# Attention layer with quantised feed-forward on eight cores: q's weights fetched behind the sixth tile's rows, residual and result of the down projection on ScalarE's queue

**Trace summary.** How to read it: one execution, slowest core, us unless ns; L and a number is a source line. 1 busy time by engine, 2 the same in 40 slices (tenths; PEclk the granted TensorE clock), 3 DMA queues, 4 the chain that set the end, 5 groups by cost and what they waited for, 6 DMA issues and landing times.

```text
span 1682.7 us, 25105 instructions; the slowest of 8 cores (1677.1 to 1682.7 us)
## 1 busy us (share of the span) xinstructions
PE 1574.8 (94%) x8937; PEld 793.0 (47%) x9108; DVE 602.4 (36%) x1137; ACT 444.9 (26%) x729; POOL 141.6 (8%) x293
## 2 busy tenths in 40 slices
PE   3589999989989999999999999999999999999996
PEld 2345544455655665444444444444444444444442
DVE  5555536543343334542222222222222222332412
ACT  3454425667776762211000000000000000000000
POOL 1000003212222220000000000000000000211201
PEclk9789999999999999999999999999999999999998
DMA  8842032102122143456444444444444444857532
GB/s 185 213 126 76 1 57 57 26 11 42 27 43 36 27 131 121 175 191 210 150 150 150 151 150 153 151 155 154 155 157 157 159 164 158 256 169 241 177 124 75
DMA packets 34983, 214.97 MB, mean 128 GB/s; under 512 B 5296, under 2 KB 5296, under 8 KB 13232
## 3 DMA queue, kind: packets, MB, share of 16 engines
q1 hardware_dynamic: 23840, 164.33, 27.8%
q0 software_dynamic: 11024, 49.03, 13.3%
HBM read 219.34 MB, written 16.78 MB: 140 GB/s over the span
## 4 chain that ended last, share of the span: by engine, by line
PE 88%; DMA 4%; issue 3%; DVE 3%; ACT 2%; DVEq 0%; POOL 0%; ACTq 0%; POOLq 0%; SPq 0%
PE ps_up__58 L1407 9%; PE ps_gate__57 L1407 9%; PE ps_up__60 L1407 9%; PE ps_gate__59 L1407 9%; DMA x<-x_oth 3%; PE ps_f__49 L725 3%; PE ps_kv__28 L546 2%; PE ps_v__29 L597 2%; PE ps_cq__31 L561 2%; PE ps_x__43 L814 2%; PE ps_y__64 L1461 1%; PE ps_y__66 L1461 1%; PE ps_y__62 L1461 1%; PE ps_y__68 L1461 1%; PE ps_y__67 L1461 1%
## 5 line engine op out<-in xcount | busy, mean ns | idle before, releaser
L1480 DVE TENSOR_SCALAR ring<-stg 128x2048 bf16<-128x2048 int32 x132 | 156.9, 1220 | 165.2 <-PE ps_y__68 L1461 128.1
L1407 PE MATMUL ps_gate__57<-h2T,ring 128*128 128x512 bf16 x688 | 154.5, 379 | 2.4 <-ACT h2T L1543 1.3
L1407 PE MATMUL ps_up__58<-h2T,ring 128*128 128x512 bf16 x691 | 154.9, 379 | 0.7
L1407 PE MATMUL ps_gate__59<-h2T,ring 128*128 128x512 bf16 x690 | 154.6, 379 | 0.7
L1407 PE MATMUL ps_up__60<-h2T,ring 128*128 128x512 bf16 x690 | 154.6, 379 | 0.7
L1513 DVE SCALAR_TENSOR_TENSOR act<-ps_up__60,sup_c__7,gate 128x1024 bf16<-128x1024 f32 x22 | 28.2, 1284 | 225.0 <-PE ps_up__60 L1407 225.0
L1407 PEld LDWEIGHTS ps_gate__57<-h2T,ring 128*128 128x128 bf16 x704 | 68.6, 98 | 84.4 <-issue 1.7
L1407 PEld LDWEIGHTS ps_up__58<-h2T,ring 128*128 128x128 bf16 x704 | 69.0, 98 | 83.0
L1407 PEld LDWEIGHTS ps_gate__59<-h2T,ring 128*128 128x128 bf16 x704 | 69.0, 98 | 83.0
L1407 PEld LDWEIGHTS ps_up__60<-h2T,ring 128*128 128x128 bf16 x704 | 68.8, 98 | 83.1
L1513 DVE SCALAR_TENSOR_TENSOR act<-ps_up__58,sup_c__7,gate 128x1024 bf16<-128x1024 f32 x22 | 28.2, 1283 | 221.4 <-PE ps_up__58 L1407 221.4
(11 more groups left out here) (334 smaller groups left out, 2596.1 us busy)
## 6 DMA issues: line engine op xcount, KB each, us to landing
stg<-wg SPq DMA_DIRECT2D x44, 1024.0 KB, 7.9
stg<-wu SPq DMA_DIRECT2D x44, 1024.0 KB, 6.5
stg<-wd SPq DMA_DIRECT2D x44, 1024.0 KB, 6.6
x<-x_oth SPq DMA_DIRECT2D x8, 1024.0 KB, 12.2
x<-x_own SPq DMA_DIRECT2D x8, 1024.0 KB, 7.3
x1t<-x_own SPq DMA_DIRECT2D x8, 1024.0 KB, 6.0
x_scr<-x1t POOLq DMA_DIRECT2D x8, 1024.0 KB, 4.5
x1r<-x_scr POOLq DMA_DIRECT2D x32, 256.0 KB, 6.1
```

Source lines behind the costliest of these rows:

```text
L1407: i = t.matmul(pp[:, nt * 512:(nt + 1) * 512], m.ring[g % RING][:, c * 128:(c + 1) * 128], m.h2T[:, c:c + 1, nt * 512:(nt + 1) * 512], sta ...
L1480: v.tensor_scalar(m.ring[i % RING][:, :], m.stg[i % STG][:, :], -128.0, None, ALU.add).then_inc(*dve.up("cast", i))
```

**Timings so far.**

| what | value |
|---|---|
| median of 3 executions | 1686.03 us (1685.12 to 1728.91) |
| the profiled execution | 1684.25 us, span of its slowest core 1682.7 us |
| spans of the eight cores | 1677.1 to 1682.7 us |
| TensorE matmul busy | 1574.8 us, 94% of the span |
| VectorE, ScalarE, GpSimd busy | 602.4, 444.9, 141.6 us |

**Task.**

```python
# per batch; 16 heads, NOPE 128, ROPE 64, VD 128, Q_LORA 768, KV_LORA 512, HID 5632
n = layernorm(x)
q = rmsnorm(n @ w_dq, g_q) @ w_uq            # q_nope, q_pe
kv = rmsnorm(n @ w_dkv, g_kv)
k_nope, v, k_pe = kv @ w_uk, kv @ w_uv, n @ w_kr
q_pe, k_pe = rope(q_pe), rope(k_pe)
scores = (q_nope @ k_nope.T + q_pe @ k_pe.T) * 192**-0.5
x = x + (softmax(causal(scores)) @ v) @ w_o
n = layernorm(x)
gate = silu(n @ ((wq_gate - 128) * s_gate[:, None]).T)
up = n @ ((wq_up - 128) * s_up[:, None]).T
x = x + (gate * up) @ ((wq_down - 128) * s_down[:, None]).T
```

**Patch.** The fetch of q's first weights waits until the rows of tile 5 (the sixth) have landed, in place of the first tile's key projection. The rows of tiles 2 and 3 wait for one weight piece less each. In the down projection ScalarE's queue, in place of GpSimd's, issues the residual reads and the result stores; the residual has eight buffers in place of four and is read eight pieces ahead. `y1` moves to another place in SBUF.

```diff
--- before.py
+++ after.py
@@ -208,8 +208,8 @@
 
     m.wo_last = at("wo_last", [128, DM], BF16, 192)
     m.x1t = [at("x1t%d" % i, [128, DM], F32, 64 + 8 * i) for i in range(2)]
-    m.x1r = [at("x1r%d" % i, [128, 512], F32, 64 + 2 * i) for i in range(4)]
-    m.y1 = [at("y1%d" % i, [128, 512], F32, 72 + 2 * i) for i in range(4)]
+    m.x1r = [at("x1r%d" % i, [128, 512], F32, 64 + 2 * i) for i in range(8)]
+    m.y1 = [at("y1%d" % i, [128, 512], F32, 84 + 2 * i) for i in range(4)]
     m.h2 = [at("h2%d" % i, [128, DM], BF16, (80, 196)[i]) for i in range(2)]
     m.gate = [at("gate%d" % i, [128, NQ], BF16, 80 + 2 * i) for i in range(2)]
     m.h2T = at("h2T", [128, 16, NQ], BF16, 84)
@@ -272,7 +272,7 @@
         self.x1_out = [c("x1_out0"), c("x1_out1")]
         self.stg_in = [c("stg_in%d" % i) for i in range(STG)]
         self.s_down_in = c("s_down_in")
-        self.x1_in = [c("x1_in%d" % i) for i in range(4)]
+        self.x1_in = [c("x1_in%d" % i) for i in range(8)]
         self.y_out = [c("y_out%d" % i) for i in range(4)]
 
     def leave(self):
@@ -425,7 +425,7 @@
     e.dma_start(out=m.gkv[:, :], in_=d.g_kv_b).then_inc(*s.gkv_in.dma("g kv"))
     for n in range(2, NT):
         if n < 4:
-            e.wait_ge(*s.wkvr_in[2 * n - 3].at("kvr"))
+            e.wait_ge(*s.wkvr_in[2 * n - 4].at("kvr"))
         elif n < 8:
             e.wait_ge(*s.act.at("h", n - 4))
         elif n >= 10:
@@ -454,7 +454,7 @@
     for i in range(4):
         e.dma_start(out=m.wkvr[:, 4 * i:4 * i + 4, :], in_=d.w_kvr[:, 4 * i:4 * i + 4, :]).then_inc(*s.wkvr_in[i].dma("kvr"))
 
-    e.wait_ge(*s.pe.at("kv", 0))
+    e.wait_ge(*s.x_in[x_slot(5)].at(5))
     for i in range(4):
         e.dma_start(out=m.wcq[:, 4 * i:4 * i + 4, :], in_=d.w_cq[:, 4 * i:4 * i + 4, :]).then_inc(*s.wcq_in[i].dma("cq"))
     e.wait_ge(*s.pe.at("kv", 5))
@@ -1331,25 +1331,6 @@
 
     e.wait_ge(*s.pe.at("o", 7, 3))
     e.dma_start(out=m.sdbc[:, :], in_=d.s_down_b).then_inc(*s.s_down_in.dma("s_down"))
-    e.wait_ge(*s.x1_out[0].at(6))
-    e.wait_ge(*s.x1_out[1].at(7))
-    e.wait_ge(*s.act.at("ln2 h", 7))
-    for ds in range(4):
-        for tt in range(8):
-            i = ds * 8 + tt
-            b = i % 4
-            if i >= 4:
-                e.wait_ge(*s.dve.at("y", i - 4))
-                e.dma_start(out=d.y_out[((i - 4) % 8) * 128:((i - 4) % 8 + 1) * 128, (i - 4) // 8 * 512:((i - 4) // 8 + 1) * 512],
-                            in_=m.y1[b][:, :]).then_inc(*s.y_out[b].dma(i - 4))
-            e.dma_start(out=m.x1r[b][:, :],
-                        in_=d.x1_scr[tt * 128:(tt + 1) * 128, ds * 512:(ds + 1) * 512]).then_inc(*s.x1_in[b].dma(i))
-    for i in range(28, 32):
-        b = i % 4
-        e.wait_ge(*s.dve.at("y", i))
-        e.dma_start(out=d.y_out[(i % 8) * 128:(i % 8 + 1) * 128, 1536:2048], in_=m.y1[b][:, :]).then_inc(*s.y_out[b].dma(i))
-    for i in range(28, 32):
-        e.wait_ge(*s.y_out[i % 4].at(i))
 
 
 def o_bank(tt, ds):
@@ -1525,9 +1506,9 @@
             if i >= 4:
                 v.wait_ge(*s.y_out[b].at(i - 4))
             v.tensor_mul(m.y1[b][:, :], m.ps_y[tt][:, :], m.sdbc[:, ds * 512:(ds + 1) * 512]).then_inc(*dve.up("scaled", i))
-            v.wait_ge(*s.x1_in[b].at(i))
+            v.wait_ge(*s.x1_in[i % 8].at(i))
             v.wait_ge(*dve.now())
-            v.tensor_add(m.y1[b][:, :], m.y1[b][:, :], m.x1r[b][:, :]).then_inc(*dve.up("y", i))
+            v.tensor_add(m.y1[b][:, :], m.y1[b][:, :], m.x1r[i % 8][:, :]).then_inc(*dve.up("y", i))
 
 
 def h2t_left(v, m, s, tt):
@@ -1561,6 +1542,24 @@
             a.wait_ge(*s.dve.at("act", hc - 2))
         a.activation(m.gate[hc % 2][:, :], m.ps_gate[hc % 2][:, :], AF.Silu,
                      scale=m.sgate_c[:, hc:hc + 1]).then_inc(*act.up("silu", hc))
+
+    a.wait_ge(*s.x1_out[0].at(6))
+    a.wait_ge(*s.x1_out[1].at(7))
+    a.wait_ge(*s.act.at("ln2 h", 7))
+
+    def residual(i):
+        a.dma_start(out=m.x1r[i % 8][:, :], in_=d.x1_scr[i % 8 * 128:(i % 8 + 1) * 128,
+                                                         i // 8 * 512:(i // 8 + 1) * 512]).then_inc(*s.x1_in[i % 8].dma(i))
+    for i in range(8):
+        residual(i)
+    for i in range(32):
+        a.wait_ge(*s.dve.at("y", i))
+        a.dma_start(out=d.y_out[i % 8 * 128:(i % 8 + 1) * 128, i // 8 * 512:(i // 8 + 1) * 512],
+                    in_=m.y1[i % 4][:, :]).then_inc(*s.y_out[i % 4].dma(i))
+        if i + 8 < 32:
+            residual(i + 8)
+    for i in range(28, 32):
+        a.wait_ge(*s.y_out[i % 4].at(i))
 
 
 def lay_out(table):
```

**Outcome.** Faster: a run takes 1.3% less time than it did.

The changed kernel takes 1663.68 us (1660.79 to 1735.18, four executions) against 1686.05 us for the kernel before in the same comparison: 22.4 us less. The ratio is 0.9866, 95% interval [0.9846, 0.9885]. The forecast was 1674.5 us, 11.5 us less, with 1669 to 1682 as the range; the direction is right and the size is not. The highest execution of either kernel fell in the chip's disturbed state, in which one die has a lower clock; the ratio leaves those out.

A forecast was written before the change was run, and what follows sets the result against it. The prediction took row arrival, slowed by q's weights on shared transfer engines, to bound the opening, TensorE everything behind it, and only the tail to count in the down projection: 1686 - 9.5 - 2 = 1674.5 us, range 1669 to 1682.

The forecast's parts named there:

- The tail: End of the down projection: only the tail counts there; fewer waits and stores issued by ScalarE give about 2 us.
- waits for rows and stores: Down projection's last tiles: without these waits the last sum starts at 1669.1 instead of 1670.25, giving 1.2 us.
- a faster issue: End of the down projection: a store issued by ScalarE gives perhaps another 1 us.
- The opening: Before the first projections: q's weights behind the sixth tile's rows remove most of the seventh's 9.15 us wait; about 9.5 us.
- the leftover contention: Opening: from 45 us q's weights still share the transfer engines with the seventh tile's rows, which arrive near 60 us.
- The earlier start of the third and fourth tiles' rows: Opening: these rows start one weight piece earlier, adding 1 to 2 us of gain.
- its price: First projection, in the way to no gain: the third tile's rows delay its last weight pieces by 4 us.
- Carried to the end: Everything behind the opening is TensorE's, so the opening's shift of about 9.5 us should carry to the end.
- That q's weights would still come in time: Opening: issued near 45 us, complete before 80, not needed by an own tile's projection before 100; costs nothing.

**Why the forecast was half the gain.**

The forecast added 9.5 us in the opening and 2 us in the down projection. Of the 22.4 us measured, the down projection gave 10.1 and the opening about 12.3.

**The tail was the main error: 2 us forecast, 10.1 us measured.** For the down projection the forecast compared the end of TensorE's last tile with the last sum, took the waits for rows and stores between them (1.2 us), and added an estimated 1 us for a faster issue. It put the stretch behind the last sum at nothing but that 1 us, without reading it. There the kernel before spends 11.8 us and the changed one 2.4 us (means; 11.8 to 12.0 and 2.4 to 2.5 over the cores). The down projection's part of the change alone took the kernel from 1685.48 to 1675.40 us. The sums of the last block gave only 0.5 us (14.04 to 13.57 us, mean of the cores; 1.2 us on the slowest, as forecast). The sign was in the trace before: the last store was issued at 1671.50 us, all transfers were over at about 1673.4 us, and the span ended at 1682.7 us.

**What the tail consists of.** What sets the end is GpSimd as the last engine of the program, after many transfers through its queue. With all stores on ScalarE and GpSimd only waiting for the last of them the end came 5.9 us behind the last sum, so 3.5 us are its late leaving alone. One store on its queue made it 6.8, four 7.0, thirty-two 9.2, and thirty-two with as many residual reads 11.8 us. From four to thirty-two transfers that is 2.21 us / 28 = 0.079 us each, from thirty-two to sixty-four 2.61 us / 32 = 0.082 us each, and from one to four 0.22 us / 3 = 0.07 us (within the spread of the cores): close to one straight line. The step from the bare wait to one store, 0.9 us, is larger, and is about what the store itself adds: GpSimd begins to issue it 0.57 us behind the sum, and it lands in 2.3 us on most cores in place of ScalarE's 2.0. What GpSimd does in that time no view shows; that it winds up something for each transfer is a reading of this line, not shown. The pieces are all of one size, so a price per byte fits as well. Whether only the transfers of the down projection count or all of the program isn't separated either: 41 earlier ones are the same in all these kernels. If they count too, 41 x 0.08 = 3.3 us (an estimate) are nearly the whole 3.5 us of GpSimd's bare late leaving. With ScalarE storing only the last four pieces in the kernel before, 8.2 of the 10.1 us were won, though GpSimd still handled 60 transfers in that stage: its last issue ended 6.4 us ahead of the last sum's end in place of 1.1 us behind it, so by this reading what it does before it leaves ran beside the last sums.

The Trainium skill, DMA: Bandwidth & Descriptors, section "Issuing engines are not separate DMA queues", says that starting transfers from several engines at once saves only the sequencer's time, which is usually small beside the transfer. For the transfers themselves the traces agree (a last piece landed in 2.3 us from GpSimd's queue and in 2.0 us from ScalarE's); for the end of the program they don't, where the choice of the engine was worth 9.4 us. The same page's section "SWDGE vs HWDGE vs iDMA" says that GpSimd's cores compute descriptors in software and append them to rings; it says nothing of what closing them takes, and no run here shows that this is the cause.

**The opening: right mechanism, term too small, 9.5 us forecast and about 12.3 measured** (22.4 less the 10.1 of the down projection). The claim was that q's weights hold up the seventh row tile's rows in the opening, and that putting them behind the sixth tile's rows removes most of the wait. With that one wait exchanged alone the kernel went from 1685.48 to 1673.44 us, 12.0 us. The mis-sized step was the leftover contention: the forecast let the seventh tile's rows arrive near 60 us, since they would still share the engines with q's weights, and counted 9.5 us, less than the 11.6 us that its own 60 us implied (71.62 before). Measured on the slowest core, the seventh tile starts at 57.65 us, 7.3 us behind the sixth against a pace of 7.0, so little of the wait was left. The sixth tile too started 5.1 us earlier, where the forecast had up to 4. The mean start of the seventh tile moved from 68.9 to 57.4 us. TensorE's granted clock was higher as well (0.96 in place of 0.88 from 84 to 126 us on the slowest core); how much of the opening's gain is the clock wasn't measured by itself.

**The earlier start of the third and fourth tiles' rows** was given 1 to 2 us of the gain. Alone it moved the seventh tile by 1.1 us and the time from 1686.79 to 1684.17 us (ratio 0.9984, interval 0.9974 to 0.9994), 2.6 us. Beside the rest of the change little of it is left: 22.4 less 12.0 and 10.1 is 0.3 us by the times, which is less than they resolve, and the last block's first product is 1.5 us earlier than with q's weights moved alone. The forecast had feared as its price that the last weights of the first projection would come 4 us late: that projection now waits 2.2 us for them on the slowest core. That wait seems not to be on the path that counts, since the third tile's statistics, behind it, still end a wait of 2.55 us for their rows; no run tests this.

**Carried to the end.** The forecast took the shift of the opening to survive to the end because TensorE bounds what lies behind. On the average of the cores it did: 11.5 us at the seventh tile, 11.8 at the thirteenth, 12.9 at the last block's first product. On the core with the longest span 15.2 us were won by the thirteenth tile and 12.9 us were left at the last block; the granted clock of the changed kernel shows two 40 us stretches at 0.96 in attention there (280 to 320 and 520 to 560 us), where the kernel before has one (320 to 360). Such stretches differ from core to core: behind 160 us the eight cores of the kernel before show thirteen, those of the changed kernel seven and two at 0.98. At 4% of 40 us each, an estimate, that is 1.0 us less a core, about what the average gains behind the thirteenth tile. Whether the change or chance set their number isn't shown.

**That q's weights would still come in time** was right: TensorE never waits for them. On the slowest core they were issued at 43.27 us, landed in about 22 us and were first used at 96.8 us, a little sooner than the forecast's 100.

**What to carry to other kernels.**

Measure a program's tail from the last arithmetic to the end of the span, on every core, before pricing anything in it; a quiet stretch there with no engine busy may belong to whichever engine closes the program. In these runs GpSimd as the last engine cost 3.5 us, and each 256 KB transfer on its queue in the last stage about 0.08 us more; moving even the last four stores to another engine's queue won most of it. In a stage that waits for arrivals at a full transfer rate, ask which bytes are needed last: putting 3 MB of weights behind the rows gave 12.0 us with one exchanged wait.

**What the runs showed of the hardware that I had not expected.**

The end of the program lay 9.3 us behind the last transfer of the kernel before, with nothing in the trace, and 0.2 us in the changed one. From 4 to 64 transfers of 256 KB on GpSimd's queue the time grows by 0.08 us each, though all but the last few had landed long before. And a bare wait on GpSimd, on semaphores raised by another engine's stores, moved the end by 3.5 us.
